# Attention in groups of four heads: one transpose of their new keys, mixing four units behind, one copy out, and other layouts at its two ends

### Which function is being tuned?

```python
q = rope(rmsnorm(einsum('bsd,ed->bse', x, Wq).reshape(b, s, 32, D)))
k = rope(rmsnorm(einsum('bsd,ed->bse', x, Wk).reshape(b, s, 8, D)))
v = einsum('bsd,ed->bse', x, Wv).reshape(b, s, 8, D)
k_all = concatenate([k_cache[block_table].reshape(b, 512, 8, D), k], axis=1)
v_all = concatenate([v_cache[block_table].reshape(b, 512, 8, D), v], axis=1)
scores = einsum('bqhd,bkhd->bhqk', q, repeat(k_all, 4)) * D ** -0.5
scores = where(valid, scores, -1e30)          # cached keys below cache_seqlens, and all the new ones
o = einsum('bhqk,bkhd->bqhd', softmax(scores), repeat(v_all, 4))
x = x + einsum('bse,de->bsd', o.reshape(b, s, 32 * D), Wo)
x = x + mlp_with_lora(x); x = x + lora_2(x); x = x + lora_3(x)      # not touched
```

### What does the change do?

New keys are laid ahead of each half of the cached ones, so their probabilities of a unit are two runs of 16. ScalarE gathers them for four heads into one tile (`copy_new`), which TensorE transposes at once. The new values of four heads are stacked on the partitions by four DMAs, a head's values in its own columns. The mixing runs four units behind the transposes, and a group of four units fills one PSUM bank, which VectorE copies out at once. `o` is stored in halves of a sequence. At the seam between stages one and two, V is staged in four buffers instead of two, and the pages of the second sequence are loaded in stage two. In stage three the split parts of `o` are laid out with the tokens of one row of queries together.

```diff
-    for slot in (0, NPP + 1):
-        sp.dma_start(kv["k"][n][:, slot, :, :].rearrange("d h k -> d (h k)"),
-                     s["k"][bass.ds(b, 1), :, :].rearrange("o d x -> d (o x)")).then_inc(kv["k_in"][n], 16)
+    sp.dma_start(kv["k"][n][:, 0, :, :].rearrange("d h k -> d (h k)"),
+                 s["k"][bass.ds(b, 1), :, :].rearrange("o d x -> d (o x)")).then_inc(kv["k_in"][n], 16)
 
 
 def load_page(sp, a, t, kv, b, n, j):
...
-        v_st = [m1[:, n, :] for n in range(2)]
+        v_st = [m1[:, 0, :], m1[:, 1, :], m2[:, 0, :], m2[:, 1, :]]
 
 
 
...
-                    if n >= LATE and b < 2:
+                    if n >= LATE and b < 1:
...
+        GROUP = 4
         PROBS = 4
+        MIX_LAG = 4
...
-        mask = [sb(f"mask{n}", [P, KEYS]) for n in range(2)]
+        mask = sb("mask", [P, KEYS])
 
         RING = 4
-        k_hi = [sb(f"k_hi{n}", [P, NPP + 2, PSIZE], F32R) for n in range(RING)]
-        k_lo = [sb(f"k_lo{n}", [P, NPP + 2, PSIZE], F32R) for n in range(RING)]
+        k_hi = [sb(f"k_hi{n}", [P, NPP + 1, PSIZE], F32R) for n in range(RING)]
+        k_lo = [sb(f"k_lo{n}", [P, NPP + 1, PSIZE], F32R) for n in range(RING)]
...
+        pnew = [sb(f"probs_new{n}", [P, GROUP, SEQ]) for n in range(2)]
         tot = [sb(f"total{n}", [P, 1]) for n in range(2)]
         inv = [sb(f"inv{n}", [P, 1]) for n in range(2)]
-        pt = [sb(f"probs_t{n}", [P, KCH, P]) for n in range(2)]
-        o = [sb(f"o_t{n}", [P, HK, P]) for n in range(2)]
+        pt = [sb(f"probs_t{n}", [P, KCH, P]) for n in range(MIX_LAG)]
+        o = [sb(f"o_t{n}", [P, GROUP, P]) for n in range(2)]
 
...
-        OUT_LAG = 4
+        GROUPS = UNITS // GROUP
+        HALVES = HK // GROUP
+        OUT_LAG = MIX_LAG + 3
...
+        def mix_bank(g, r=None):
+
+            at = (6 + g % 2) * BANK
+            return ps[:, at:at + BANK] if r is None else ps[:, at + r * P:at + r * P + P]
+
+
+        CHUNK = [c // CPH * WIDE + KHALF + c % CPH * P for c in range(KCH)]
 
...
+                def store(b, half):
+
+                    sp.wait_ge(o_done, b * HALVES + half + 1)
+                    sp.dma_start(s["o"][half * GROUP:half * GROUP + GROUP, :, bass.ds(b * P, P)].rearrange("k d x -> d k x"),
+                                 o[half][:, :, :]).then_inc(o_st[half], 16)
+
+                def load_v_new(b, n):
+
+                    by_head = lambda v: v.rearrange("s (g r d) -> s g r d", g=HALVES, r=GROUP)
+                    for r in range(GROUP):
+                        sp.dma_start(by_head(vn[n][r * SEQ:r * SEQ + SEQ, :])[:, :, r, :],
+                                     by_head(s["v"][bass.ds(b * SEQ, SEQ), :])[:, :, r, :]).then_inc(vn_in[n], 16)
+
+
+                for n in range(4):
+                    sp.wait_ge(kv["v_out"][n], TILES // 2 * 16)
 
...
+                        if not first or n == 1:
                             load_new(sp, s, kv, b, n)
                             for j in range(KLOAD):
                                 load_page(sp, a, t, kv, b, n, j)
+                                if j == 3 and (not isinstance(b, int) or b >= 3):
+                                    store(b - 3, 1)
+                        if not first:
 
                             sp.wait_ge(pv_done, (b - 1) * HK)
-                        sp.dma_start(vn[n][0:SEQ, :], s["v"][bass.ds(b * SEQ, SEQ), :]).then_inc(vn_in[n], 16)
+                        load_v_new(b, n)
                         if not first:
-                            store(it - 1, n)
+                            store(b - 2, 0)
...
-                        if at == OUT_LAG - 1:
+                        if at == HK - 1:
...
                     for c in range(KCH):
-                        nc.tensor.transpose(ps[:, (4 + b) * BANK + c * P:(4 + b) * BANK + c * P + P],
-                                            src[:, CHUNK[c]:CHUNK[c] + P], ident)
-                    wait(pe, o_done, u - 1)
-                    nc.tensor.transpose(ps[0:SEQ, (6 + b) * BANK:(6 + b) * BANK + P], src[:, NEW:NEW + SEQ], ident)\
-                      .then_inc(pt_done, 1)
+                        last = nc.tensor.transpose(ps[:, (4 + b) * BANK + c * P:(4 + b) * BANK + c * P + P],
+                                                   src[:, CHUNK[c]:CHUNK[c] + P], ident)
+                    last.then_inc(pt_done, 1)
+
+                def transpose_new(it, j):
+
+                    g = j // GROUP
+                    pe.wait_ge(pnew_done, it * UNITS + j + 1)
+                    wait(pe, o_done, it * GROUPS + g - 1)
+                    nc.tensor.transpose(mix_bank(g, 0), pnew[g % 2][:, :, :].rearrange("p r k -> p (r k)"), ident)\
+                      .then_inc(pn_done, 1)
 
                 def mix(it, j):
 
-                    u, n, h, b = it * UNITS + j, j // HK, j % HK, j % 2
+                    u, n, h = it * UNITS + j, j // HK, j % HK
+                    g, r = j // GROUP, j % GROUP
                     if h == 0:
                         pe.wait_ge(v_in[n], (it + 1) * 16 * KCH)
-                        pe.wait_ge(vn_in[n], (it + 1) * 16)
+                        pe.wait_ge(vn_in[n], (it + 1) * 16 * GROUP)
+                    if r == 0:
+                        pe.wait_ge(pn_out, it * GROUPS + g + 1)
                     pe.wait_ge(pt_out, u + 1)
-                    dst = ps[:, (6 + b) * BANK + P:(6 + b) * BANK + 2 * P]
+                    dst, cols = mix_bank(g, r), slice(h * D, h * D + D)
                     for c in range(KCH):
-                        nc.tensor.matmul(dst, vg[n][:, c, h * D:h * D + D], pt[b][:, c, :], start=(c == 0), stop=False)
-                    nc.tensor.matmul(dst, vn[n][:, h * D:h * D + D], pn[b][:, :], start=False, stop=True)\
-                      .then_inc(pv_done, 1)
+                        nc.tensor.matmul(dst, vg[n][:, c, cols], pt[r][:, c, :], start=(c == 0), stop=False)
+                    nc.tensor.matmul(dst, vn[n][:, cols], pn[g % 2][:, :], start=False, stop=True).then_inc(pv_done, 1)
 
                 def body(it, first, last):
                     for j in range(UNITS):
                         transposes(it, j)
-                        if j >= 1:
-                            mix(it, j - 1)
+                        if j % GROUP == GROUP - 1:
+                            transpose_new(it, j)
+                        if j >= MIX_LAG:
+                            mix(it, j - MIX_LAG)
                         elif not first:
-                            mix(it - 1, UNITS - 1)
+                            mix(it - 1, j - MIX_LAG + UNITS)
...
-                    wait(act, pv_done, u - 1)
-                    nc.scalar.activation(pt[b][:, :, :].rearrange("p c x -> p (c x)"), bank(ps, 4 + b), ACT.Copy)
-                    nc.scalar.activation(pn[b][0:SEQ, :], ps[0:SEQ, (6 + b) * BANK:(6 + b) * BANK + P], ACT.Copy)\
+                    wait(act, pv_done, u + 1 - MIX_LAG)
+                    nc.scalar.activation(pt[j % MIX_LAG][:, :, :].rearrange("p c x -> p (c x)"), bank(ps, 4 + b), ACT.Copy)\
                       .then_inc(pt_out, 1)
+                    if j % GROUP == GROUP - 1:
+                        g = j // GROUP
+                        act.wait_ge(pn_done, it * GROUPS + g + 1)
+                        wait(act, pv_done, (it * GROUPS + g - 1) * GROUP)
+                        nc.scalar.activation(pn[g % 2][:, :], mix_bank(g, 0), ACT.Copy).then_inc(pn_out, 1)
+
+                def copy_new(it, j):
+
+                    act.wait_ge(prob_done, it * UNITS + j + 1)
+                    if j % GROUP == 0:
+                        wait(act, pn_done, it * GROUPS + j // GROUP - 1)
+                    src = pr[j % PROBS][:, :].rearrange("p (g x) -> p g x", g=2)[:, :, 0:KHALF]
+                    nc.scalar.activation(pnew[j // GROUP % 2][:, j % GROUP, :].rearrange("p (g x) -> p g x", g=2), src,
+                                         ACT.Copy).then_inc(pnew_done, 1)
 
...
+                        if j >= 1:
+                            copy_new(it, j - 1)
+                        elif not first:
+                            copy_new(it - 1, UNITS - 1)
 
...
-                def out(it, j):
-
-                    u, n, h = it * UNITS + j, j // HK, j % HK
-                    dve.wait_ge(pv_done, u + 1)
-                    if h == 0:
-
-                        wait(dve, o_st[n], it * 16)
-                    at = (6 + j % 2) * BANK + P
-                    nc.vector.tensor_copy(o[n][:, h, :], ps[:, at:at + P]).then_inc(o_done, 1)
+                def out(it, g):
+
+                    dve.wait_ge(pv_done, (it * GROUPS + g + 1) * GROUP)
+
+                    wait(dve, o_st[g % 2], (it * 2 + g // 2) * 16)
+                    nc.vector.tensor_copy(o[g % 2][:, :, :].rearrange("p r x -> p (r x)"), mix_bank(g)).then_inc(o_done, 1)
 
...
-                        if at(OUT_LAG):
-                            out(*at(OUT_LAG))
+                        if at(OUT_LAG) and (j - OUT_LAG) % GROUP == GROUP - 1:
```

(86 more changed lines are left out.)

### What did one profiled run look like?

The page is one execution under the profiler, slowest core; times in us unless marked ns, Lnnn a source line. Parts: engine busy times, 40 slices in busy tenths (PEclk is TensorE's granted clock), DMA queues, the critical chain, the costliest instruction groups (busy, mean ns, idle before and its releaser), DMA issues. The chain is left out here.

```text
span 1524.2 us, 31472 instructions
## 1 busy us (share of the span) xinstructions
PE 1454.4 (95%) x9132; PEld 1292.2 (85%) x9132; DVE 1029.0 (68%) x2333; ACT 909.7 (60%) x2158; POOL 721.1 (47%) x1009
## 2 busy tenths in 40 slices
PE   5999999969999999999999999989999999999998
PEld 3878888848999999999999999977777788778886
DVE  8989999408999999989999998843322323243324
ACT  5878888617888888878888887742320322123221
POOL 6656565437778777777778777410000022000100
PEclk8999999988999999999999999999999999999999
DMA  5224242585888988888888888675210433432311
GB/s 160 84 84 164 84 161 115 153 271 172 286 284 288 289 284 278 274 260 274 285 284 287 290 285 261 253 287 207 86 79 1 152 113 111 142 115 70 97 55 50
DMA packets 191453, 284.80 MB, mean 187 GB/s; under 512 B 15649, under 2 KB 151073, under 8 KB 185378
## 3 DMA queue, kind: packets, MB, share of 16 engines
q1 hardware_dynamic: 163490, 184.15, 36.8%
q0 software_dynamic: 27904, 99.90, 19.0%
HBM read 239.95 MB, written 44.04 MB: 186 GB/s over the span
## 5 line engine op out<-in xcount | busy, mean ns | idle before, releaser
L839 PE MATMUL ps<-probs_t,v_pages 128*128 128x128 f32 x2048 | 271.4, 276 | 2.0 <-DMA v_pages<-in_v_rows,v_rows_now 2.0
L890 ACT ACTIVATE probs<-probs,low 128x544 f32<-128x544 f32 x256 | 192.1, 750 | 114.9 <-DVE low L934 112.5
L839 PEld LDWEIGHTS ps<-probs_t,v_pages 128*128 128x128 f32 x2048 | 249.0, 192 | 5.8 <-DMA v_pages<-in_v_rows,v_rows_now 2.3
L927 DVE TENSOR_TENSOR k_lo<-k_pages,k_hi 128x576 fp32r<-128x576 f32 x256 | 198.0, 774 | 57.3 <-ACT k_hi L867 57.3
L114 PE MATMUL ps<-k_hi,q_lo 128*128 128x272 f32 x512 | 171.7, 335 | 26.3 <-DVE k_lo L927 17.5
L934 DVE CUSTOM_DVE_ANT_0 probs<-ps,mask 128x544 f32<-128x544 f32 x256 | 182.9, 715 | 0.0
L921 DVE TENSOR_SCALAR probs<-probs,inv 128x544 f32<-128x544 f32 x256 | 150.4, 588 | 37.8 <-PE ps L116 4.0
L114 PE MATMUL ps<-w_qkv_hi,x_lo 128*128 128x512 f32 x384 | 161.3, 420 | 14.1 <-POOL w_qkv_lo L597 8.6
L867 ACT ACTIVATE k_hi<-k_pages 128x576 fp32r<-128x576 f32 x256 | 170.6, 667 | 5.7 <-PEq L294 5.7
L215 POOL DMA_INDIRECT v_pages<-in_v_rows,v_rows_now x128 | 130.9, 1023 | 58.5 <-issue 32.2
L202 POOL DMA_INDIRECT k_pages<-in_k_pages,k_rows_now x128 | 130.6, 1020 | 55.1 <-issue 29.2
(11 more groups left out here) (135 smaller groups left out, 3246.3 us busy)
## 6 DMA issues: line engine op xcount, KB each, us to landing
k_pages<-in_k_pages SPq DMA_DIRECT2D x384, 128.0 KB
q_scratch<-k_pages SPq DMA_DIRECT2D x8, 2048.0 KB, 7.3
q<-q_scratch SPq DMA_DIRECT2D x32, 512.0 KB
o_scratch<-o_t SPq DMA_DIRECT2D x32, 512.0 KB
o_in<-o_scratch SPq DMA_DIRECT2D x16, 1024.0 KB, 8.9
w_qkv<-in_w_qkv SPq DMA_DIRECT2D x11, 1024.0 KB, 8.9
w_gu<-in_w_gu SPq DMA_DIRECT2D x22, 512.0 KB, 3.9
k_pages<-k_scratch SPq DMA_DIRECT2D x64, 128.0 KB
```

Of the source, the lines that this page charges most:

```text
L839: nc.tensor.matmul(dst, vg[n][:, c, h * D:h * D + D], pt[b][:, c, :], start=(c == 0), stop=False)
L890: nc.scalar.activation(p[:, :], p[:, :], ACT.Exp, bias=low[b][:, 0:1], scale=-1.0, accum_out=tot[b][:, :]).then_inc(exp_done, 1)
L927: nc.vector.tensor_tensor(k_lo[j % RING][:, :, :], kg[n][:, :, h, :], k_hi[j % RING][:, :, :], ALU.subtract)\
```

### What were the times without the change?

| | |
|---|---|
| profiled execution | 1526.0 us, span 1524.2 us |
| busy: TensorE, VectorE, ScalarE, GpSimd | 1454.4, 1029.0, 909.7, 721.1 us |
| stretch 500 to 700 us (attention): the same four | 195.13, 185.14, 161.97, 157.34 us |
| the same stretch: DMA share, rate | 0.87, 279 GB/s |
| granted clock: 340 to 380 us, 380 to 1110 us | 0.86, 1.00 |
| product with x_hi in stage one (L115), 128x512 | 397 ns |
| six scores products of one unit, first to last start | 0.85 us (705.30 to 706.15 us) |
| start of the scores of successive units | 700.43, 702.87, 705.30, 707.73 us |
| first issue of keys for successive sequences (L182) | 661.79, 682.00, 701.85 us |

### What did the forecast say?

It took the attention's loop through VectorE and ScalarE as the bound, not TensorE. Sum: 1525.5 + 23 (wide copy) - 6 (products with Wo) - 7 (seam) = 1535.5 us; predicted 1535 us, range 1496 to 1562.

### What happened to the run time?

The edit cost 6.2% of the run time.

The changed kernel takes 1619.91 us (median of 4 runs, 1618.11 to 1620.95) against 1525.86 us: the ratio is 1.0615, interval 1.0597 to 1.0634, 94 us slower. The forecast was 1535 us, in the range 1496 to 1562.

A forecast was written before the change was run, and what follows sets the result against it.

The forecast's parts named there:

- TensorE is not the bound; the loop lowest, exponential, reciprocal, division is: Attention: the loop through VectorE and ScalarE sets the pace, 2.65 us a unit, so fewer TensorE transposes count nothing.
- Four copies of 0.284 us become one of about 0.68, and the reciprocal comes 0.36 us later once a group, 23 us: VectorE in the attention: the wide 128x512 copy delays every fourth unit, adding 23 us over 64 groups.
- Products with Wo: 6 us back: Products with Wo: contiguous operands give back 8 ns on each of 768 products, 6 us.
- Seam: 12 us back, 5 lost: Seam: four buffers for V save perhaps 12 us; the second sequence's pages, issued later, take 5 back.
- SyncE's three further issues a sequence may delay the keys, which would cost more: SyncE's queue in the attention: three more issues a sequence may delay the keys; no size given, not in the sum.
- The rival: Attention: TensorE bounds, VectorE hides the wide copy; 21 + 6 + 7 us go, about 1491 us; faster by over 0.2%: 0.33.

### Why was the prediction wrong?

The main cause: the mixing runs four units behind instead of one, and two queues that keep their order pay for it. SyncE waits for the last mixing of an earlier sequence before it loads the new values, and the keys of the next sequence stand behind that wait: 73.0 us of 450 to 950 us, against 0.3 us before. GpSimd's gather of values, moved behind the late mixing, stands ahead of the last four queries of a sequence. Without SyncE's wait and its loads the kernel took 1563.3 us instead of 1619.9, with the same loads into a spare tile and only the wait gone 1560.9, and with GpSimd's gather also back at its early place, into a spare buffer and so without a wait for the mixing, 1525.8 us: the whole loss. No run put the lag itself back; that it makes the wait is read from the kernels, where a mixing that ended 5.7 us ahead of the issue before would come three units, 7.3 us, later. The Trainium skill, page "DMA: Bandwidth & Descriptors", section "Anatomy of one DMA — SWDGE (gpsimd) path", says that DMA engines do not wait on semaphores and that any wait happens on the issuing sequencer before dispatch; the trace agrees for SyncE, which issued nothing from 723.2 to 727.0 us and went on 0.2 us after the mixing.

- "TensorE is not the bound; the loop lowest, exponential, reciprocal, division is": the first half held. With the waits gone TensorE had a spaced transpose less in three of four units, and the sequences still took 20.7 us, not the 18.8 that TensorE's estimated 2.35 us a unit would allow. The second half is not shown. The unit of 2.65 us that it was read from was a long one, since eight of them would be 21.2 us a sequence where 20.0 were measured; its neighbours took 2.35 to 2.72 us.
- "Four copies of 0.284 us become one of about 0.68, and the reciprocal comes 0.36 us later once a group, 23 us": the copy measured 0.684 us, the delay 1.96 - 1.64 = 0.32 us in a clean group. With SyncE's wait gone and the gather early, the attention was 25 us longer than before, close to the term, but with that copy cut to a quarter as well the kernel became 11 us slower, not 20 faster. The step is real on VectorE, its effect on the time is not shown, and the match of 25 with 23 may be luck.
- "Products with Wo: 6 us back": 7.9 us. "Seam: 12 us back, 5 lost": the attention began 17.3 us earlier, and ScalarE then waited 4.66 us once for the keys of the second sequence. Both gains were right in kind and put too small.
- "SyncE's three further issues a sequence may delay the keys, which would cost more": this is the step that failed. It named the right queue and gave it no price in the sum, and it saw only the issues. The wait in front of them, which the diff moves only by moving the mixing (`mix(it, j - MIX_LAG)`), it did not see, nor what the gather's new place does to the last queries. The wait is the larger part: without it, and with all four loads still issued, 59 us came back. The issues cost as long as they stand behind it (with three of the four loads left out and the wait kept the kernel took 1592.9 us, 27 less) and nothing once it is gone. The sum held 23 us more for the attention, and it measured 117.7.
- The rival, 1491 us with TensorE as the bound and the wide copy hidden, missed as well.

A part of the loss may be the clock. After some of TensorE's waits its granted clock fell to 0.50, the 1.2 GHz level, for about 3 us (after the wait of 2.35 us that ended at 720.22 us, it was 0.50 from 722 to 724 us), and after others it did not (after the wait of 2.58 us that ended at 791.09 us it stayed 1.00). Over 450 to 950 us the mean was 0.95 after, 0.97 without SyncE's wait, and 1.00 both before and with the gather early and without SyncE's wait. The Trainium skill, page "TensorE: Matmul & The Clock Gate", section "Part 1: The HAM clock gate (the "warmup" mystery)", says that the throttled state is the default and activity releases it; the trace agrees in that the clock was back at 1.00 by 725.5 us while TensorE worked on. What it cost by itself was not measured; an estimate from the mean of 0.95 is at most 25 us of these 500 us, if TensorE's pace set the time throughout, which it did not.

Partly open: by which link GpSimd's gather, ahead of the last four queries, costs 37 us once SyncE's wait for the mixing is gone. The traces show two. With that wait and its loads gone, SyncE waited 90.2 us of 450 to 950 us for the split of the last query, which stands ahead of the next keys, and TensorE waited 14.5 us for queries; with the gather early these were 3.5 us and none. No run took one of them away alone. Putting the gather back where it was, with its wait for the mixing, took 1656.9 us, for GpSimd then waited 102.8 us; loading the queries behind the keys took 1588.4 us, and they then landed last.

### What carries over to other kernels?

A longer lag between two stages is paid by whoever waits for the later one. Before lengthening it, list every wait on its semaphore, on the engines that issue DMAs above all, and ask what stands behind that wait in the same queue; then put the wait where nothing urgent follows. Where several engines have almost no slack, as here TensorE with 19.4 us of the 20.0 us a sequence (8 units of 2.43 us) and GpSimd with 5.8 us of waits for TensorE in 540 us, shortening the work of another may gain nothing (VectorE's smaller copy: 11 us slower), and shifting one's phase can lose a lot.

### What did the runs show of the hardware?

- Four small loads of 32 KB more in a queue, 2.9 us of issues, changed the time by less than the spread (1560.9 against 1563.3 us), where the queue would have stood still for a query anyway; behind a late wait, three such loads fewer saved 27 us (1592.9 against 1619.9 us).
- A load of the queries, issued as the last of a sequence's loads, reached GpSimd 7.4 us after its issue (728.0 to 735.4 us), with the DMA share at 1.00 in that stretch and 0.76 over 450 to 950 us.
- Operands of 512 columns in one dense run, instead of 16 runs of 32, made successive products with Wo start 0.227 us apart instead of 0.237 (1109.39 to 1112.79 us in 15 steps after, 1059.62 to 1062.94 in 14 before).
